# Moving the copy of a tile's turned x from ScalarE to VectorE and four steps of the tile up by one slot

**Profiler page.** The page is one execution under the profiler, slowest core; times in us unless marked ns, Lnnn a source line. Parts: engine busy times, 40 slices in busy tenths (PEclk is TensorE's granted clock), DMA queues, the critical chain, the costliest instruction groups (busy, mean ns, idle before and its releaser), DMA issues.

```text
span 4358.2 us, 89597 instructions
## 1 busy us (share of the span) xinstructions
PE 3886.1 (89%) x24432; PEld 2889.3 (66%) x24432; DVE 3288.9 (75%) x4286; ACT 3164.2 (73%) x5570; POOL 2882.9 (66%) x2357
## 2 busy tenths in 40 slices
PE   7888999988999899998999889998999989999764
PEld 4665677765777567766677657775577756776521
DVE  6996499975998669975899749996599866997412
ACT  6995499945998379964899449993599837996310
POOL 5995199933998259961899529993399825997100
PEclk9999899989999899998999899998999989999797
DMA  4111044421443234440344314442144312443053
GB/s 136 53 53 61 31 135 148 149 77 56 149 145 125 64 101 147 148 130 25 128 146 145 109 36 141 145 142 76 61 145 146 127 60 94 150 148 119 24 198 135
DMA packets 181985, 480.58 MB, mean 110 GB/s; under 512 B 23056, under 2 KB 25872, under 8 KB 165264
## 3 DMA queue, kind: packets, MB, share of 16 engines
q1 hardware_dynamic: 169360, 435.86, 30.7%
q0 software_dynamic: 12416, 42.21, 2.9%
HBM read 407.67 MB, written 61.93 MB: 108 GB/s over the span
## 4 chain that ended last, share of the span: by engine, by line
PE 36%; ACT 27%; issue 20%; DVE 9%; POOL 4%; ACTq 1%; DVEq 0%; POOLq 0%; DMA 0%; SPq 0%
ACT v_tok L847 12%; PE ps L454 11%; ACT dA L807 9%; PE ps L488 5%; DVE hs L1139 5%; PE ps L562 4%; POOL hC L1330 4%; PE ps L551 4%; PE ps L471 3%; PE ps L708 3%; PE ps L698 1%; PE ps L463 1%; ACT hT L779 1%; ACT hs L908 1%; PE ps L672 1%
## 5 line engine op out<-in xcount | busy, mean ns | idle before, releaser
L1330 POOL TENSOR_TENSOR hC<-hs,c_bc 128x512 f32<-128x512 f32 x2048 | 2552.7, 1296 | 220.3 <-DVE hs L1139 177.3
L1139 DVE TENSOR_TENSOR_SCAN hs<-dA,ps 128x512 f32<-128x512 f32 x2048 | 2373.7, 1206 | 198.4 <-PE ps L562 155.8
L847 ACT ACTIVATE v_tok<-x1T,b_tok 128x512 f32<-128x512 f32 x2048 | 1403.1, 710 | 60.3 <-PE ps L562 44.6
L807 ACT ACTIVATE dA<-dtT,a_neg 128x508 f32<-128x508 f32 x2048 | 1425.2, 709 | 16.2 <-DVE hs L1139 11.5
L551 PE MATMUL ps<-ident,hC 128*128 128x128 f32 x8192 | 1245.6, 275 | 46.5 <-POOL hC L1330 11.9
L562 PE MATMUL ps<-ident,v_tok 128*128 128x128 f32 x8192 | 1242.6, 274 | 22.8 <-ACT v_tok L847 14.3
L562 PEld LDWEIGHTS ps<-ident,v_tok 128*128 128x128 f32 x8192 | 976.2, 141 | 400.1 <-issue 277.4
L551 PEld LDWEIGHTS ps<-ident,hC 128*128 128x128 f32 x8192 | 943.0, 140 | 120.4 <-POOL hC L1330 115.7
L471 PE MATMUL ps<-w_gu,x2T 128*128 128x512 f32 x1216 | 642.2, 629 | 19.3 <-ACT x2T L784 11.2
L1346 POOL TENSOR_TENSOR v_tok<-alibi,negm 128x2048 f32<-128x2048 f32 x32 | 144.4, 4513 | 414.8 <-DVE hs L1193 346.6
L488 PE MATMUL ps<-w_down,hT 128*128 128x512 f32 x608 | 317.1, 614 | 82.5 <-ACT hT L779 82.4
(11 more groups left out here) (156 smaller groups left out, 3177.3 us busy)
## 6 DMA issues: line engine op xcount, KB each, us to landing
c_bc<-c_dram SPq DMA_DIRECT2D x512, 256.0 KB, 3.3
w_gu<-in_gu SPq DMA_DIRECT2D x128, 1024.0 KB, 7.0
w_down<-in_down SPq DMA_DIRECT2D x128, 512.0 KB, 3.8
xg<-xs_dram SPq DMA_DIRECT2D x120, 260.0 KB, 3.7
ys_dram<-pbc SPq DMA_DIRECT2D x120, 256.0 KB, 3.4
x_raw<-in_x SPq DMA_DIRECT2D x8, 1024.0 KB, 6.3
dA<-in_ctx SPq DMA_DIRECT2D x8, 1024.0 KB, 5.3
uT<-k_one SPq DMA_DIRECT2D x128, 64.0 KB, 2.0
```

The source lines that it names most:

```text
L807: act_fn(dA[:, c, :, 1:P], dtT[:, c, :].rearrange("p (b t) -> p b t", b=GB)[:, :, 1:P], ACT.Exp, scale=a_neg[:, c, bass.ds(n, 1)]).then_in ...
L847: act_fn(v_tok[:, slot, b, :], u_tok[:, b, :], ACT.Copy, scale=b_tok[:, b, bass.ds(n, 1)]).then_inc(v_act, 1)
L1139: v.tensor_tensor_scan(hs[:, c, :], dA[:, c, :, :].rearrange("p b t -> p (b t)"), bank(4 + (DC * j + c) % 3), 0.0, ALU.mult, ALU.add).then ...
L1330: g_.tensor_tensor(hC[:, c, :], hs[:, c, :], c_bc[:, j % AHEAD, :], ALU.mult).then_inc(hc_done, 1)
```

**Starting point.**

| | before |
|---|---|
| median of the timed runs | 4361.53 us |
| profiled execution, own time | 4359.92 us |
| its span | 4358.2 us |
| granted TensorE clock, mean | 0.954 |
| TensorE busy | 3886.1 us (89%) |
| VectorE busy | 3288.9 us (75%) |
| ScalarE busy | 3164.2 us (73%) |
| GpSimd busy | 2882.9 us (66%) |

**Reference program.**

```python
x = layernorm(x + ssm(x))            # selective scan, 512 channels x 64 states, 128 steps
x = layernorm(x + xattn(x, ctx))     # 16 query heads, 4 key/value heads, ALiBi
x = layernorm(x + ffn(x))            # 8 routed experts, top 2, and a shared one

def ffn(x):                          # x: tokens x 512, inner width 256
    shared = silu(x @ shared_gate_w) * (x @ shared_up_w) @ shared_down_w
    logits = x @ router_w
    top_val, top_idx = top_k(logits, 2)
    probs[t, top_idx] = sigmoid(top_val)
    gate, up = split(einsum('etd,edf->etf', probs.T[:, :, None] * x[None], gate_up_w), 2)
    return shared + einsum('eti,eid->etd', silu(gate) * up, down_w).sum(axis=0)
```

**Patch.** ScalarE's copy of the turned x out of PSUM (slot 5) becomes a VectorE copy in slot 1. The four gate-up steps on TensorE go from slots 5 to 8 to slots 4 to 7, tanh on ScalarE from 12 to 11, the copy of h on ScalarE from 15 to 14, and on VectorE the sum of the weights from 6 to 5 and the gating from 10 to 9. The turn of h stays in slot 12, and the two down steps in 14 and 15.

```diff
@@ tensor: tile_slot
                 if s == 1:
                     turn_rows(g, r, q)
-                elif 5 <= s < 9:
-                    tile_gu(g, r, q, s - 5, s - 4)
+                elif 4 <= s < 8:
+                    tile_gu(g, r, q, s - 4, s - 3)
                 elif s == 12:
                     turn_h(g * UNITS + GB + r * TPR + q, 7)
@@ scalar: tile_slot
-            def copy_x(t, q):
-                act.wait_ge(xt_ready, t + 1)
-                act_fn(xT[q], bank(7).rearrange("p (k t) -> p k t", k=DC), ACT.Copy).then_inc(xT_done, 1)
-
             def tile_slot(g, r, q, s):
 
                 t, u = g * TILES + r * TPR + q, g * UNITS + GB + r * TPR + q
-                if s == 5:
-                    copy_x(t, q)
-                if s == 12:
+                if s == 11:
                     act.wait_ge(ph_done, t + 1)
                     tanh(u, 7, p_half[:, 0:1])
-                if s == 15:
+                if s == 14:
                     copy_h(u, 7)
@@ vector: tile_slot
-                if s == 6:
+                if s == 1:
+                    dve.wait_ge(xt_ready, t + 1)
+                    v.tensor_copy(xT[q], bank(7).rearrange("p (k t) -> p k t", k=DC)).then_inc(xT_done, 1)
+                if s == 5:
                     dve.wait_ge(p_picked, t + 1)
                     v.tensor_reduce(p_half[:, :], p_own[:, :], AX.X, ALU.add).then_inc(ph_done, 1)
-                if s == 10:
+                if s == 9:
                     dve.wait_ge(ph_done, t + 1)
                     glu(u, 7, p_half[:, 0:1])
```

**Forecast.** The prediction took ScalarE to pace the tiles beside the scan, with four engines nearly full. From 4361.5 us it took 70 us for 105 tiles and added 2 us for the last group: 4293 us, range 4258 to 4338.

**Effect.** The kernel now needs 1.5% less time.

| | before | after |
|---|---|---|
| median of the timed runs | 4360.25 us (4 runs) | 4292.55 us (4 runs, 4290.59 to 4302.54) |
| ratio to before | | 0.9851, 95% interval 0.9831 to 0.9871 |
| profiled execution, own time | 4359.92 us | 4292.6 us |
| its span | 4358.2 us | 4290.9 us |
| a tile beside the scan, mean of 98 intervals | 21.466 us | 20.822 us |

The last four lines are measured from one VectorE copy to pbc (the buffer for a tile's output; the copy ends a tile) to another. Of the 67 us that the profile lost, 63.2 lie in the tiles beside the scan. The 3.7 us between the groups are not all of one kind: single stretches vary between 214 and 222 us in the kernel before, and between 214 and 217 in the one after (the last, from group 7 to the tail, 175 and 178).

What follows compares the result with a forecast made beforehand.

Steps and rivals of the forecast that it cites:

- 20.75 us forecast for a tile beside the scan: Tile running together with the next group's scan: predicted to take 20.75 us after the change, against 21.42 us before.
- the 0.67 us to be saved: Tiles beside the scan: 0.67 us less each, over 7 groups x 15 tiles, 70 us in all.
- taking the 0.57 us copy of x off ScalarE shortens the tile: ScalarE's tile of work, said to pace the cycle: the 0.57 us copy of x leaves this ring.
- ScalarE's room: ScalarE, busy 20.94 us of a 21.42 us tile: idle once per tile, 0.45 us, behind the down matmuls.
- should remove most of the 0.45 us: Copy of h one slot earlier: removes most of ScalarE's 0.45 us idle time behind the late down matmuls.
- VectorE's waits in the gate-up burst would be filled: VectorE's 1.63 us idle a tile, mostly before scans waiting for TensorE: TensorE's greater lead fills most of these waits.
- The last group's tiles, +2 us: Last group's 15 tiles, running alone as one chain: the copy becomes about 0.1 us longer, 2 us in all.
- The way to the other side: TensorE gains no lead, VectorE's scans lengthen 0.6 us a tile, about 4425 us; slower by over 0.3% given chance 0.09.
- two halves: ScalarE's saving: 0.57 us copy of x leaving, plus most of 0.45 us idle from the earlier copy of h.

**Why the time came out as predicted, and in part for another reason.**

**The time and the place.** 4293 us were predicted and 4292.55 measured, a ratio of 0.9851 (0.9831 to 0.9871). The 20.75 us forecast for a tile beside the scan were 20.82, the 0.67 us to be saved were 0.644; 63 of the profile's 67 us lie in those tiles.

**The main cause: the copy of h one slot earlier in ScalarE's list.** Before, the down matmuls of a tile waited 0.71 us for ScalarE's copy of h behind slot 15, and ScalarE in turn waited behind down. A ring, a chain of steps that ends where it began one tile later, ran from down over the turn of v behind it to ScalarE's slot 1 (1.66 us), over ScalarE's list without a wait to the copy of h (19.25), and to the next down (0.51): 21.42 us, the tile. A second ring through the same copy of h was only 0.09 us shorter: TensorE from down to its turn of v in slot 7 (11.16), on to ScalarE's slot 9 (0.73 where ScalarE waits for it), to the copy of h (8.93) and to down (0.51), 21.33 us. The copy of h stands at the end of both. With nothing but this copy moved to slot 14 a tile took 20.986 us instead of 21.466, and the kernel 0.9881 of its time before. With everything changed but the copy of h, a tile took 21.915 us and the kernel 1.0124 of its time before. The moves of gate-up and gating bring the remaining 0.16 us a tile, and only together with the copy of h: without it they put a third gate-up step of TensorE into the second ring, where TensorE then took 11.80 us instead of 11.16.

**The step that failed: taking the 0.57 us copy of x off ScalarE shortens the tile.** The prediction said that ScalarE paces the cycle with its whole tile of work and that most of the saving comes from this copy leaving its list. The first half fits the trace of the kernel before, where the ring over ScalarE's whole list closes at the tile's 21.42 us. The second half failed. With the copy moved to VectorE and all else as before a tile took 21.43 us, 0.04 less, and the kernel 0.9982 (0.9967 to 0.9998) of its time. With the slots moved and ScalarE still copying x the tile took 20.82 us, just as in the full change; with a spare copy given to ScalarE in the changed kernel, 20.82 again. Two things in the traces account for it. The second ring lay 0.09 us below the first, so there was little to gain before it took over. And VectorE's copy entered that ring: it delays a scan, and TensorE's turn of v in slot 5 waits for the PSUM bank that this scan frees (its weight load shows 0.23 us), so that TensorE's way from down to slot 7 stayed at 11.16 us, although gate-up no longer waited for ScalarE's copy. How the two share in it no run divides.

**ScalarE's room.** The prediction took ScalarE to be idle for 0.45 us a tile. Short waits don't show as idle time: one dA lasts 0.71 us in the trace, but the next instruction starts 0.61 us after it. In the tile read after the change ScalarE starts late three times, by 0.64 us together, of which 0.30 show as idle; a spare copy, which delays the next start by 0.52 us, fits in and cost nothing there.

**The copy of h "should remove most of the 0.45 us".** Right in direction, too small in role: it was counted as less than half of what ScalarE gains, and was 0.48 of the tile's 0.644 us by itself.

**VectorE's waits in the gate-up burst would be filled.** Largely so: it was busy for 20.07 of 20.86 us in the tile read after, against 19.79 of 21.42 before, and of its waits for TensorE one of 0.49 us is left. With the slots moved it takes the extra copy without setting the pace, as the same 20.82 us with and without it show; with the slots of before the scan behind it held TensorE up, as told above.

**The last group's tiles, +2 us.** The copy became 0.09 us longer (0.69 for 0.60), as said. The stretch was 156.5 us against 156.8, at a mean granted clock of 0.96 against 0.93; against the kernel with the slots alone (152.7 us, at 0.97) it was 3.8 us longer. How much of this is the copy and how much the clock, these runs don't divide.

**The way to the other side.** It was that TensorE gains no lead, the copy lengthens VectorE's string of scans by 0.6 us a tile, and the kernel takes 4425 us. With the copy of x moved and no slot, TensorE came no sooner to slot 7 (11.16 us from down, as before) and the kernel took 4356.9 us: one of VectorE's waits of 0.51 us in the burst was gone, so the copy did not add its full length. The kernel with only the copy of h left behind came near the number, 4415.8 us, but by the second ring, which closes at 21.97 us over TensorE and ScalarE without VectorE.

So the number came from two halves whose sum was right and whose shares were wrong, and that it fell within 1 us is luck. As a change, moving the copy to VectorE brought nothing: with the slots alone the kernel took 4284.0 us, a ratio of 0.9820 (0.9787 to 0.9852) against 0.9851 (0.9831 to 0.9871) with both. That no tile beside the scan differs is shown; whether the 8.5 us between the medians belong to the copy is not.

The Trainium skill, Perfetto Trace Analysis, Identifying the Most-Contended Engine, says to take the engine with the highest occupancy as the bottleneck and to optimize it first. This trace does not bear that out for an interleaved loop: ScalarE had the highest (20.94 of 21.42 us), and 0.57 us less on it gave 0.04, while one of its steps moved up by a slot, with its load as it was, gave 0.48. The same page, Optimization Strategy, says to look for the gaps on the engine that is being optimized and for the semaphore that ends them. Done for TensorE, the trace agrees: its 0.71 us gap before down, ended by the copy of h, marked the step that was worth moving.

**What to carry to other kernels.**

When four engines run in-order lists against each other and all are over 90% busy, don't rank them by busy time: walk the ring through one period, from each wait to what ended it, and check that the steps sum to the period. Then look for the next shorter ring, here 0.09 us below: work that is not in both rings buys no more than the difference, and a step that is in both, here the copy of h, can be worth more when moved past one slot than another is when taken off the list. Look also at where the moved work lands on the other engine and who waits there. And test the parts of a change apart: here the move to another engine gained next to nothing, one copy moved by one slot gained most, and the rest without that copy made the kernel slower.

**What was not expected of the hardware.**

Three kernels with different loads on ScalarE and VectorE (the copy of x on VectorE, on ScalarE, and on VectorE with a spare one on ScalarE) had the same tile of 20.82 us, within 0.002 us in the mean. In the tiles read of the first two kernels each of the four engines was busy for about 95% or more of it (ScalarE for 20.78 of 20.86 us where it copies x), and still the copy changed nothing. The like copy out of PSUM, 128x512, took 0.57 to 0.62 us on ScalarE and 0.66 to 0.69 us on VectorE.
